# A four-layer residual kernel on one core: the ordering copy moved behind the x1 store, K pieces moved up by one channel, and the last two channels' rows handed over inside SBUF

## The chip, the core and the metric

The kernel runs on 1 core of a Trainium2 chip. The time is device microseconds of one execution, median of several runs. Engines are named as in the profile: PE (matmul), PEld (weight load), DVE (VectorE), ACT (ScalarE), POOL (GpSimd), SP (SyncE); SPq, ACTq and POOLq are their queues, from which DMAs are issued.

## What is computed

Four residual layers on `x` of shape (128, 64, 1024), float32 (batch, channel, time):

```
x = x + L0(x, length)       # a long convolution per channel; K comes from 64 complex modes; masked by length
x = x + L1(x, A1, B1, id1)  # low-rank adapter: (x @ B[id].T) @ A[id].T, rank 16, 8 adapters
x = x + L2(x, A2, B2, id2)  # the same with 64 adapters
x = x + L3(x, W, bias, id3) # 64 x 64 mixing of the channels, weights and bias by subject
```

L0 in full: `y = irfft(rfft(u * mask) * rfft(K))[:L] + u * mask * D`, then `y * mask`, with `K[h, l] = 2 Re sum_n Cs[h, n] exp(dtA[h, n] l)`.

## The kernel before

The program has three stages, and all engines meet between them.

**Setup** (`setup_stage`) makes constants, the tables for the first eight channels of K, and turns the small adapter table A1 and B1.

**The channel stage** (`channel_stage`) walks the 64 channels, eight to a turn (index `i`, and `u` 0 to 7 in it, `h = 8i + u`). For a channel, PE turns the next channel's x (`turn`, eight transposes, L187) and then does 42 matmuls (L1065) of the current one against Toeplitz pieces of K: a low half, a high half, and a common part. ACT and DVE split the turned x into high and low fp16 parts (`high_x`, `high_sum`, `low_x`), ACT copies the common part out of PSUM (`copy_common`, L853), DVE adds it to the high half (L1031) and writes both halves over x where the mask is set (L1013, L1035). ACT then stores the finished channel to the DRAM tensor `x1_rows` (`store_x1`, L846), one channel behind the common copy. Eight slots `x_slot` hold x; SP reloads a slot seven channels ahead once its store has landed (L723), and loads the Toeplitz pieces three channels ahead (L179, L180).

Two jobs run beside this. The first makes K for the next eight channels in pieces: `k_turns_u` and `k_turns_v` on DVE in `u` 6 and 7, `k_decay` on ACT in 6 and 7, `k_trig` on ACT in `u` 1, `k_combine` in 1 and `k_tables` in 2 on DVE, `k_products` on PE behind channel `u` 2, `k_first` in 3, `k_high` and `k_low` in 4, and eight stores of the result on SP in 5 (`store_k`, L344), for whose landing SP waits before it goes on. The second runs in turns 1 to 4 and takes a group of eight adapters in every four channels: SP loads B and A (L767, L768) into `bsel` and `outt`; ACT puts A in order (`by_k`, L883, here called the ordering copy); PE turns B (`turn_b`, L1112, behind `u` 0 and 4), turns A (L1138, behind 1 and 5) and joins them with A1 (L1146, behind 2 and 6). `turn_b` behind `u` 4 waits for `k_low`, because both use the same PSUM bank. Turns 1 to 3 are a loop, turns 5 to 7 are written out.

Every engine executes its instructions in program order, so the order in `body` is the order on the engine. On ACT in `u` 0 and 4 of a grouped turn it is: `high_x`, `high_sum`, (`k_high`), ordering copy with its wait for the load, `copy_common`, `store_x1`. SP is as strict: it waits for the store of channel `h - 1` in iteration `h`, and the next load of a group is issued in `u` 2 and 6, behind these waits.

**The pair stage** (`pair_stage`) reads `x1_rows` back as 64 pairs of batches (128 rows: two batches by 64 channels), one load of 512 KB each (`load_x1`, L368), and applies the three other layers. PE's order there is L1373 (transposes), L1392, L1419, L1386, L1431, L1401 and L1402. POOL clears small tiles (L1259 to L1262), copies the adapters (`bsel`, L1251; `mp`, L1286) and gathers A rows. The loads of the first three pairs are issued by SP at the end of the channel stage, once every channel's store has landed.

## Time and profile before

| | us |
|---|---|
| median of 3 runs | 787.24 (786.22 to 790.58) |
| the profiled execution | 788.08 |
| its span on the core | 786.3 |
| PE busy | 717.3 (91%) |
| DVE, ACT, POOL busy | 577.4, 430.4, 381.6 |
| busy share of the 16 DMA engines | 0.8 or more in most of the 40 slices |

The span divides into the setup (0 to 36 us), the channel stage (36 to 503) and the pair stage (503 to 786). PE's busy time is modelled and pipelined, so the idle rows and the distance between equal pieces of work say more than the 91%. A wait of several semaphores is put down to the one that came last.

### The profile page before, as it was taken

The page shows a single profiled execution, that of the slowest core. Times are in us where ns is not written, and L with a number is a line of the kernel's source. Part 1 is how long each engine was busy: PE and PEld are TensorE (multiplying, and loading weights), DVE is VectorE, ACT ScalarE, POOL GpSimd, SP SyncE. Part 2 cuts the span into 40 slices and gives each one's busy share as a digit, 9 for nine tenths or more (in the row PEclk, how much of TensorE's full clock was granted, in tenths as well). Part 3 has the DMA queues.
Part 4 walks back from the last instruction along what each step waited for, and adds up shares of the span by engine and source line. Part 5 has one row for each costly group of instructions (what it writes and reads, how often), then busy time and mean ns, then how long its engine had stood idle before and what let it go on. Part 6 is the DMA issues. An engine that isn't in the chain of part 4 may idle for free.

```text
span 786.3 us, 19415 instructions
## 1 busy us (share of the span) xinstructions
PE 717.3 (91%) x6624; PEld 542.2 (69%) x6624; DVE 577.4 (73%) x1109; ACT 430.4 (55%) x743; POOL 381.6 (49%) x679
## 2 busy tenths in 40 slices
PE   2299979979899999899989999499999999999997
PEld 2277767857677687677767777377776777777774
DVE  7677885755787668577776666278888888888885
ACT  5444444543653654553643333158777777777775
POOL 1000188888882000004766700267667676766672
PEclk9599998989999999999999999779999999999999
DMA  6487898799899889889898895579999999999974
GB/s 212 118 267 228 273 323 282 226 308 321 254 317 313 277 282 315 299 250 307 267 310 282 251 346 206 216 248 322 317 306 315 309 323 315 321 314 306 330 261 159
DMA packets 122235, 220.03 MB, mean 280 GB/s; under 512 B 20738, under 2 KB 80706, under 8 KB 122178
## 3 DMA queue, kind: packets, MB, share of 16 engines
q1 hardware_dynamic: 103026, 166.56, 66.5%
q10 hardware_dynamic: 9936, 33.59, 10.8%
q0 software_dynamic: 9216, 19.15, 7.9%
q8 instruction: 31, 0.51, 0.2%
q14 instruction: 26, 0.21, 0.1%
HBM read 146.35 MB, written 72.91 MB: 279 GB/s over the span
## 4 chain that ended last, share of the span: by engine, by line
PE 66%; DMA 14%; DVE 5%; SPq 4%; issue 3%; ACT 2%; POOL 1%; POOLq 0%; ACTq 0%; DVEq 0%
PE ps L1065 27%; PE ps L1386 10%; PE ps L1373 7%; DMA outt<-in_L_cond_A 7%; PE ps L1419 5%; DMA x_rows<-xt 5%; PE ps L187 5%; PE ps L1402 3%; PE ps L1401 3%; PE ps L1392 2%; SPq L344 1%; PE ps L1431 1%; DMA d_rows<-khl 1%; SPq L180 1%; PE ps L308 1%
## 5 line engine op out<-in xcount | busy, mean ns | idle before, releaser
L1065 PE MATMUL ps<-toep,xTh 128*128 128x512 f16 (+3 forms) x1024 | 215.1, 306 | 2.6 <-issue 2.6
L1065 PE MATMUL ps<-toep,xTl 128*128 128x512 f16 (+3 forms) x512 | 149.4, 305 | 0.0
L1065 PEld LDWEIGHTS ps<-toep,xTh 128*128 128x128 f16 x1024 | 99.3, 100 | 57.3 <-issue 8.3
L811 POOL DMA_INDIRECT gnow<-g_rows,idx_g x64 | 58.6, 916 | 146.0 <-DMA g_rows<-g_out 119.8
L787 POOL DMA_INDIRECT wnow<-in_L_cond_weights,idx_w x64 | 61.8, 965 | 104.0 <-DVEq L1001 86.9
L1031 DVE TENSOR_TENSOR ps<-ps,common 128x512 f32<-128x512 f32 x64 | 44.6, 698 | 91.8 <-ACT common L853 91.6
L1256 POOL DMA_INDIRECT asel<-a_rows,idx_a x64 | 72.2, 1128 | 76.5 <-PE ps L1402 73.5
L1251 POOL COPY bsel<-bt 128x256 f16 x256 | 92.7, 405 | 3.1 <-issue 2.9
L1341 DVE TENSOR_TENSOR xTl<-ps,xTh 128x1024 f16<-128x1024 f32 x64 | 78.3, 1224 | 13.2 <-ACT xTh L1300 9.2
L1065 PE MATMUL ps<-diff,xTh 128*128 128x256 f16 x512 | 87.3, 273 | 0.0
L210 DVE TENSOR_TENSOR xTl<-ps,xTh 128x1024 f16<-128x1024 f32 x64 | 77.6, 1212 | 0.0
L853 ACT ACTIVATE common<-ps 128x256 f32<-128x256 f32 x64 | 24.3, 380 | 96.0 <-PE ps L1065 95.9
L1300 ACT ACTIVATE xTh<-ps 128x1024 f16<-128x1024 f32 x64 | 65.4, 1022 | 11.8 <-PE ps L1373 11.8
L1065 PE MATMUL ps<-diff,xTl 128*128 128x256 f16 x256 | 69.8, 273 | 0.0
L1065 PEld LDWEIGHTS ps<-toep,xTl 128*128 128x128 f16 x512 | 51.0, 100 | 26.8 <-issue 2.9
L194 ACT ACTIVATE xTh<-ps 128x1024 f16<-128x1024 f32 x64 | 65.3, 1021 | 0.0
L200 ACT ACTIVATE xSh<-xS 128x256 f16<-128x256 f32 x64 | 26.7, 417 | 51.3 <-DVE xS L209 48.7
L1419 PE MATMUL ps<-bsel,xTh 128*128 128x64 f16 x1024 | 54.6, 195 | 0.0
L1419 PEld LDWEIGHTS ps<-bsel,xTh 128*128 128x128 f16 x1024 | 53.0, 99 | 0.9
L1419 PE MATMUL ps<-bsel,xTl 128*128 128x64 f16 x512 | 52.7, 195 | 0.0
L1314 ACT ACTIVATE outt<-ps,bias_t 128x1024 f32<-128x1024 f32 x32 | 35.7, 1115 | 30.7 <-PE ps L1402 30.7
L209 DVE TENSOR_TENSOR xS<-ps,xS 128x256 f32<-128x256 f32 x64 | 26.9, 420 | 33.9 <-ACT xTh L194 33.6
(226 smaller groups left out, 1729.7 us busy)
## 6 DMA issues: line engine op xcount, KB each, us to landing
toep<-k_rows SPq DMA_DIRECT2D x64, 384.0 KB, 6.5
diff<-d_rows SPq DMA_DIRECT2D x64, 384.0 KB, 8.6
xt<-in_x SPq DMA_DIRECT2D x32, 512.0 KB, 5.0
x_rows<-xt ACTq DMA_DIRECT2D x32, 512.0 KB, 5.0
xt<-x_rows SPq DMA_DIRECT2D x32, 512.0 KB
out_dram<-outt SPq DMA_DIRECT2D x32, 512.0 KB
out_dram<-diff SPq DMA_DIRECT2D x32, 512.0 KB, 7.6
toep<-x_rows SPq DMA_DIRECT2D x24, 512.0 KB, 6.8
```

What stands on the lines that cost most here:

```text
L194: nc.scalar.activation(m.xTh[:, u % 2, :, :], m.turned, ACT.Copy).then_inc(m.xTh_ready, 1)
L210: V.tensor_tensor(m.xTl[:, u % 2, :, :], m.turned, m.xTh[:, u % 2, :, :], ALU.subtract).then_inc(m.xTl_ready, 1)
L787: gp.indirect_dma_start(m.wnow[:, v, :], None, w_src, bass.IndirectOffsetOnAxis(ap=m.idx_w[:, q:q + 1], axis=0)).then_inc(w_gathered[v // ...
L811: gp.indirect_dma_start(m.gnow[:, v, :], None, m.g_rows, bass.IndirectOffsetOnAxis(ap=m.idx_g[0:64, q:q + 1], axis=0)).then_inc(g_gathered ...
L1065: last = PE.matmul(out, xs[x_part], rhs(part), start=start and k == 0, stop=stop and k == 2)
L1251: GP.tensor_copy(m.bsel[:, u % 2, n, :, :, :].rearrange("p s j r -> p (s j r)"), table[:, bass.ds(ids[n], 1), :, :, :].rearrange("p o s j ...
L1256: gp.indirect_dma_start(m.asel[:, p % U, :], None, m.a_rows, bass.IndirectOffsetOnAxis(ap=m.idx_a[:, p:p + 1], axis=0)).then_inc(a_gathere ...
L1300: S.activation(m.xTh[:, u % 2, :, :], psT, ACT.Copy).then_inc(x1Th_ready, 1)
L1341: V.tensor_tensor(m.xTl[:, u % 2, :, :], psT, m.xTh[:, u % 2, :, :], ALU.subtract).then_inc(x1Tl_ready, 1)
L1373: last = PE.transpose(psT[:, j, :], x1_slot(m, u)[:, j * P:(j + 1) * P], ident[:])
L1386: PE.matmul(o, w[:, bass.ds(p, 1), :].rearrange("p o d -> p (o d)"), xp[:, u % U, cut], start=(k == 0), stop=False)
L1419: done = PE.matmul(psZ, xT[:, u % 2, j, :], m.bsel[:, u % 2, :, b, j, :], start=(j == 0 and k == 0), stop=(j == J - 1 and k == 2))
```

## The change

In the channel stage the ordering copy goes behind `copy_common` and `store_x1` on ACT. `k_trig` and `k_combine` go to `u` 0, `k_tables` to `u` 1, `k_decay` of `dv` from `u` 6 to 5, `k_turns_v` from 7 to 6. Turns 5 and 6 become a loop; so turn 6 also does the turns and decays of a ninth block, whose parameters are zeros appended to `par`. In the setup, DVE's two copies of the turned A1 go up, and the mask down behind them. At the end of the channel stage, SP loads channels 0 to 61 of the first three pairs as soon as channel 61 is stored, and takes channels 62 and 63 of these pairs by small transfers (two rows of 4 KB each) from the SBUF tiles in which they were made; the last store no longer holds the end of the stage, and the pair stage waits for the parts by `x1_parts` and for the last store by `last_stored`.

```diff
@@ setup, vector
                 k_combine(nc, m, dve, 0)
                 k_tables(nc, m, dve, 0)
-                V.tensor_scalar(m.mask[:], iota_t, m.lenf[:, 0:1], None, ALU.is_lt).then_inc(mask_ready, 1)
+                dve.wait_ge(a_high, 1)
+                turned = blocks(4).rearrange("p k t -> p t k")
+                V.tensor_copy(a1f.rearrange("p (t k) -> p t k", k=J), turned).then_inc(m.a1_copied, 1)
                 k_first(nc, m, dve, 0, 6)
                 k_low(nc, m, dve, 0, 6)
+                V.scalar_tensor_tensor(at[:, 1, :]...).then_inc(a_low, 1)
+                V.tensor_scalar(m.mask[:], iota_t, m.lenf[:, 0:1], None, ALU.is_lt).then_inc(mask_ready, 1)
                 low_x(nc, m, dve, 0, 0)
                 k_turns_u(nc, m, dve, 1)
                 k_turns_v(nc, m, dve, 1)
@@ turns
-            for i in range(GROUPED + 1, TURNS - 1):
-                body(i, make_k=True, start_k=i < TURNS - 2)
+            with eng.Fori(GROUPED + 1, TURNS - 1) as i:
+                body(i, make_k=True, start_k=True)
@@ channel stage, sync, its end
-                for u in range(XU):
-                    sp.wait_ge(x1_stored[u], 16 * (TURNS + (1 if u == XU - 1 else 0)))
-
-                for p in range(3):
-                    load_x1(m, sp, p, p)
+                for u in range(XU - LATE):
+                    sp.wait_ge(x1_stored[u], 16 * TURNS)
+
+                for p in range(EARLY):
+                    for b in range(2):
+                        sp.dma_start(x1_slot(m, p)[H * b:H * b + H - LATE, :], m.x1_rows[2 * p + b, 0:H - LATE, :]).then_inc(m.x1_parts[p], 16)
+                for h in range(H - LATE, H):
+                    sp.wait_ge(low_ready, h + 1)
+                    sp.wait_ge(x1_ready, h + 1)
+                    for p in range(EARLY):
+                        sp.dma_start(x1_slot(m, p)[h:P:H, :], x_slot(m, h % XU)[2 * p:2 * p + 2, :]).then_inc(m.x1_parts[p], 16)
+                sp.wait_ge(x1_stored[XU - 2], 16 * TURNS)
@@ channel stage, scalar
-                        if make_k and u == 1:
+                        if make_k and u == 0:
                             k_trig(nc, m, act, i + 1)
...
-                        if start_k and u == 6:
+                        if start_k and u == 5:
                             act.wait_ge(m.tables_ready, i + 2)
                             k_decay(nc, m, i + 2, m.dv, 0, m.decay_v_ready)
...
-                        if group and u % U == 0:
-
-                            act.wait_ge(a_loaded, 16 * g)
-                            S.activation(by_k..., nat_a..., ACT.Copy).then_inc(a_ordered, 1)
                         if not (first and u == 0):
                             copy_common(h - 1, first and u < 2)
                         if not (first and u < 2):
                             store_x1(h - 2, (u - 2) % XU)
+                        if group and u % U == 0:
+
+                            act.wait_ge(a_loaded, 16 * g)
+                            S.activation(by_k..., nat_a..., ACT.Copy).then_inc(a_ordered, 1)
@@ channel stage, vector
+                        if make_k and u == 0:
+                            k_combine(nc, m, dve, i + 1)
                         if make_k and u == 1:
-                            k_combine(nc, m, dve, i + 1)
-                        if make_k and u == 2:
                             k_tables(nc, m, dve, i + 1)
...
                         if start_k and u == 6:
                             k_turns_u(nc, m, dve, i + 2)
-                        if start_k and u == 7:
                             k_turns_v(nc, m, dve, i + 2)
@@ pair stage, sync
-                for p in range(3, XU - 1):
+                for p in range(EARLY - 1):
+                    sp.wait_ge(m.x1_parts[p], 16 * (2 + LATE))
+                    sp.sem_inc(m.x1_loaded[p], 16)
+
+                sp.wait_ge(m.last_stored, 32)
+                for p in range(EARLY, XU - 1):
                     load_x1(m, sp, p, p)
+                sp.wait_ge(m.x1_parts[EARLY - 1], 16 * (2 + LATE))
+                sp.sem_inc(m.x1_loaded[EARLY - 1], 16)
```

Here `EARLY, LATE = 3, 2`, `XU = 8`, `H = 64`, `TURNS = 8`.

How the instructions stand on two engines. First ACT in a grouped turn, `u` 4 and 5, before. In the names, `outt` in L883 is both the loaded A and the ordered A, `x_rows` is `x1_rows`.

```order
L200 ACTIVATE xSh<-xS 128x256
L325 ACTIVATE khl<-ps 64x128 x2
L883 ACTIVATE outt<-outt 128x1024
L853 ACTIVATE common<-ps 128x256
L846 DMA x_rows<-xt 128x1024
L193 ACTIVATE xS<-ps 128x256
L194 ACTIVATE xTh<-ps 128x1024
L200 ACTIVATE xSh<-xS 128x256
L853 ACTIVATE common<-ps 128x256
L846 DMA x_rows<-xt 128x1024
L891 ACTIVATE bt<-ps 128x8x128
```

The same place on ACT after the change (line numbers are ten or so higher).

```order
L203 ACTIVATE xSh<-xS 128x256
L328 ACTIVATE khl<-ps 64x128 x2
L863 ACTIVATE common<-ps 128x256
L856 DMA x_rows<-xt 128x1024
L897 ACTIVATE outt<-outt 128x1024
L196 ACTIVATE xS<-ps 128x256
L197 ACTIVATE xTh<-ps 128x1024
L203 ACTIVATE xSh<-xS 128x256
L258 ACT_TABLE_LOAD
L258 ACTIVATE k_dv<-step,par 128x32 x8
L863 ACTIVATE common<-ps 128x256
L856 DMA x_rows<-xt 128x1024
```

The ordering copy moved behind one common copy and one store, and a table load with eight small activations moved ahead of the next common copy and the next store.

Second, SP at the end of the channel stage and the start of the pair stage, before.

```order
L179 DMA toep<-k_rows 128x2x768
L180 DMA diff<-d_rows 128x4x384
L368 DMA xt<-x_rows 128x1024 x3
L719 UNCONDITIONAL_BRANCH
L1212 UNCONDITIONAL_BRANCH
L368 DMA xt<-x_rows 128x1024
L368 DMA toep<-x_rows 128x1024 x3
```

And after; `x1l` are the tiles of channels 62 and 63.

```order
L182 DMA toep<-k_rows 128x2x768
L183 DMA diff<-d_rows 128x4x384
L781 DMA xt<-x_rows 62x1024 x6
L786 DMA xt<-x1l 2x1024 x6
L722 UNCONDITIONAL_BRANCH
L1221 UNCONDITIONAL_BRANCH
L371 DMA xt<-x_rows 128x1024
L371 DMA toep<-x_rows 128x1024 x3
```

Three loads of 512 KB became six of 62 rows and six of two rows, all ahead of the end of the stage.

## Rows read from the trace of the kernel before

**Rows 1.** Waits of PE in the channel stage, 36 to 500 us: us, times, longest

```profile
PE ps L1112 <- DVE khl L333: 8.5, 3, 3.6
PE ps L308 <- DVE k_tv L296: 5.5, 5, 3.0
PE ps L1065 <- ACT common L853: 3.2, 1, 3.2
PE ps L187 <- DVE xSl L213: 2.8, 4, 1.3
```

**Rows 2.** Chain that ended last, one undisturbed channel, 445 to 525 us: start, us, what

```profile
457.07 0.87 PE ps L187 x8
457.94 5.22 PE ps L1065 x42
```

**Rows 3.** Timeline of PE: start us, us, line, operation, count, idle before and its releaser

```profile
117.83 1.97 PE L308 MATMUL ps<-k_tv,u_all 128*128 128x64 f32 x8 [2.96 <-DVE k_tv L296]
...
167.54 1.97 PE L187 MATMUL ps<-ident,xt 128*128 128x128 f32 x8 [0.91 <-DVE xSl L213]
...
175.76 1.04 PE L1138 MATMUL ps<-ident,outt 128*128 128x128 f32 x8
...
201.11 1.09 PE L1112 MATMUL ps<-ident,bsel 128*128 128x128 f32 x8 [3.59 <-DVE khl L333]
...
209.82 1.04 PE L1138 MATMUL ps<-ident,outt 128*128 128x128 f32 x8
...
517.83 0.63 PE L1392 MATMUL ps<-qt,mp 128*128 128x128 f32 x2
```

**Rows 4.** Timeline of ACT, two ordering copies and what follows the second

```profile
162.72 1.06 ACT L883 ACTIVATE outt<-outt 128x1024 f32<-128x1024 f32 x1 [10.04 <-DMA outt<-in_L_cond_A]
...
195.10 1.06 ACT L883 ACTIVATE outt<-outt 128x1024 f32<-128x1024 f32 x1 [4.18 <-DMA outt<-in_L_cond_A]
...
198.51 0.42 ACT L200 ACTIVATE xSh<-xS 128x256 f16<-128x256 f32 x1 [0.75 <-DVE xS L209]
198.78 0.34 ACTq L846 DMA_DIRECT2D x_rows<-xt  x1
...
205.83 1.28 ACT L255 ACT_TABLE_LOAD   x1
207.12 1.81 ACT L255 ACTIVATE k_dv<-step,par 128x32 f32<-128x32 f32 x8
```

**Rows 5.** Timeline of SP's queue, from the x load in `u` 4 to the A load

```profile
203.55 0.73 SPq L723 DMA_DIRECT2D xt<-in_x  x1
...
212.52 0.41 SPq L179 DMA_DIRECT2D toep<-k_rows  x1
...
216.38 0.61 SPq L768 DMA_DIRECT2D outt<-in_L_cond_A  x1
```

**Rows 6.** The A loads (tile `outt`, SP), 80 to 320 us: time to landing

```profile
DMA to landing us min/median/max: 7.6/8.7/10.5
```

**Rows 7.** Timeline of DVE: the end of the setup, the end of a slow `k_tables`

```profile
34.38 1.20 DVE L644 SCALAR_TENSOR_TENSOR asel<-ps,asel 128x1024 f16<-128x1024 f32 x1
...
117.06 0.71 DVE L296 TENSOR_TENSOR k_tv<-k_tv,k_dv 128x256 f32<-128x256 f32 x1
```

**Rows 8.** Chain that ended last, end of the channel stage

```profile
500.93 1.98 DMA x_rows<-x1l
...
503.02 3.64 DMA xt<-x_rows
```

**Rows 9.** Timeline of POOL, start of the pair stage

```profile
505.02 0.20 POOL L1259 MEMSET qt<- 128x128 f32 x1 [47.59 <-POOLq L719]
...
516.97 0.35 POOL L1286 COPY mp<-g_pairs 64x32 f32<-64x32 f32 x2
```

**Rows 10.** Busy time by stretch: us, PE, PEld, DVE, ACT, POOL, clock, DMA share, GB/s

```profile
285.90:347.40 61.50, 57.99 (x491) 45.83 (x490) 40.95 (x70) 30.81 (x64) 0.00 (x0) 0.97 0.87 284
347.40:397.60 50.20, 49.86 (x411) 38.67 (x410) 36.93 (x66) 24.89 (x56) 26.80 (x32) 1.00 0.89 277
```

More of the change, by code:

```diff
@@ L30 @@
 KP = E // 2
+EARLY, LATE = 3, 2
 A_SCALE = 64.0
@@ L103, in storage @@
     m.khl = sb("khl", [P, 2, KP, TC], F16)
-    m.par = sb("par", [P, 4, H], F32)
+    m.par = sb("par", [P, 4, H + E], F32)
     m.step = sb("step", [P, 2, TC], F32)
@@ L136, in storage @@
     m.x1_loaded = [sem(f"x1_loaded{u}") for u in range(XU)]
+    m.x1_parts = [sem(f"x1_parts{u}") for u in range(EARLY)]
+    m.last_stored = sem("last_stored")
     m.a_stored = sem("a_stored")
@@ L456, in _ @@
             def _(gp):
+                gp.memset(m.par[:, :, H:H + E], 0.0)
                 gp.memset(m.k0add[:], 0.0).then_inc(k0_cleared, 1)
@@ L476, in _ @@
                 act.wait_ge(packed_turned, 1)
-                S.activation(par[:, 0:2, :], ps[:, 7, 0:2 * H].rearrange("p (n h) -> p n h", n=2), ACT.Copy).then_inc(m.par01_ready, 1)
+                S.activation(par[:, 0:2, 0:H], ps[:, 7, 0:2 * H].rearrange("p (n h) -> p n h", n=2), ACT.Copy).then_inc(m.par01_ready, 1)
                 act.wait_ge(m.par01_ready, 1)
@@ L619, in _ @@
                 dve.wait_ge(packed_turned, 2)
-                V.tensor_copy(par[:, 2:4, :], ps[:, 6, 0:2 * H].rearrange("p (n h) -> p n h", n=2)).then_inc(m.par_ready, 1)
+                V.tensor_copy(par[:, 2:4, 0:H], ps[:, 6, 0:2 * H].rearrange("p (n h) -> p n h", n=2)).then_inc(m.par_ready, 1)
                 dve.wait_ge(const_made, 3)
@@ L633, in _ @@
                 k_tables(nc, m, dve, 0)
-                V.tensor_scalar(m.mask[:], iota_t, m.lenf[:, 0:1], None, ALU.is_lt).then_inc(mask_ready, 1)
+                dve.wait_ge(a_high, 1)
+                turned = blocks(4).rearrange("p k t -> p t k")
+                V.tensor_copy(a1f.rearrange("p (t k) -> p t k", k=J), turned).then_inc(m.a1_copied, 1)
                 k_first(nc, m, dve, 0, 6)
                 k_low(nc, m, dve, 0, 6)
+                V.scalar_tensor_tensor(at[:, 1, :].rearrange("p (t k) -> p t k", k=J), turned, A_SCALE,
+                                       at[:, 0, :].rearrange("p (t k) -> p t k", k=J), ALU.mult, ALU.subtract).then_inc(a_low, 1)
+                V.tensor_scalar(m.mask[:], iota_t, m.lenf[:, 0:1], None, ALU.is_lt).then_inc(mask_ready, 1)
                 low_x(nc, m, dve, 0, 0)
@@ L639, in _ @@
                 k_turns_v(nc, m, dve, 1)
-                dve.wait_ge(a_high, 1)
-                turned = blocks(4).rearrange("p k t -> p t k")
-                V.tensor_copy(a1f.rearrange("p (t k) -> p t k", k=J), turned).then_inc(m.a1_copied, 1)
-                V.scalar_tensor_tensor(at[:, 1, :].rearrange("p (t k) -> p t k", k=J), turned, A_SCALE,
-                                       at[:, 0, :].rearrange("p (t k) -> p t k", k=J), ALU.mult, ALU.subtract).then_inc(a_low, 1)
                 dve.wait_ge(m.xS_ready, 1)
@@ L879, in body @@
                             S.activation(a1c[:, 0, :, :], group_turned, ACT.Copy, scale=A_SCALE).then_inc(m.a1_high, 1)
+                        if not (first and u == 0):
+                            copy_common(h - 1, first and u < 2)
+                        if not (first and u < 2):
+                            store_x1(h - 2, (u - 2) % XU)
                         if group and u % U == 0:
@@ L884, in body @@
                                          nat_a.rearrange("p (a k r) -> p k a r", a=8, k=J), ACT.Copy).then_inc(a_ordered, 1)
-                        if not (first and u == 0):
-                            copy_common(h - 1, first and u < 2)
-                        if not (first and u < 2):
-                            store_x1(h - 2, (u - 2) % XU)
                         if group and u % U == 1:
@@ L911, in _ @@
                     cut = slice(half * HALF, (half + 1) * HALF)
-                    act.dma_start(m.x1_rows[:, H - 1, cut], x_slot(m, XU - 1)[:, cut]).then_inc(x1_stored[XU - 1], 16)
+                    act.dma_start(m.x1_rows[:, H - 1, cut], x_slot(m, XU - 1)[:, cut]).then_inc(m.last_stored, 16)
             @block.vector
```

## The prediction

> **What bounds the kernel now.** I first looked at how far apart equal work of PE lies. An undisturbed channel is 0.87 us of transposes and 5.22 us of matmuls, 6.09 us together [rows 2]. 64 of these, with the transposes of the groups (17 times 0.88), eight joins (1.34), seven K products (0.88) and the biases (0.3), are 422 us. The stage took 462.5 us, from 36.4 to 498.9. So PE, which otherwise is the bound, lost 40 us here, 22.6 of them idle and the rest mostly at a lower clock after an idle time: from 201.11 to 209.82 there are 8.71 us [rows 3] for work of 6.97 (a channel and eight transposes), so an idle time of 3.6 us costs 1.7 more behind it. In the pair stage PE has no gap worth naming behind the first pairs, and the change does not touch it there.
>
> Second, who ended the waits [rows 1]. Three kinds matter. I give each with its slow clock, as the excess of the distance between PE's transposes over the undisturbed one. (K) `k_products` waits for `k_tables`: 5.5 us idle in five waits, with the slow clock 7.0 us in turn 1, then 1.4, 0.8, 0.5 and 0.6, together 10.3. (U4) `turn_b` behind `u` 4 waits for `k_low`, which hangs on the ordering copy: 8.5 us idle, 5.7, 3.8 and 4.8 with the clock, together 14.3. (U0) behind `u` 0 PE waits for the common copy and the next channel's split: 1.8, 7.3 and 0.6, together 9.7. The sum is 34.3 of the 40. The grouped turn against the plain one, 61.5 to 50.2 us [rows 10], shows the same: 5.4 more of adapter work, the rest waits.
>
> Third, what stands behind U4 and U0. The ordering copy at 195.10 had waited 4.18 us for the load of A, the one at 162.72 had waited 10.04 [rows 4]. The load takes 7.6 to 10.5 us to land [rows 6]. Its issue hangs on SP's order. For `u` 4: the store of channel `8i`, issued when channel `8i + 1` is done at 175.76 [rows 3], must land, then x, Toeplitz pieces, B and A are issued; A landed at 195.1, 19.3 us later. For `u` 0: the store of channel `8i + 3` at 198.78 [rows 4] must land, then x at 203.55, eight K stores and their landing, Toeplitz at 212.52, A at 216.38 [rows 5], landed at 226.9, 28.1 us after that store.
>
> **What the change does, part by part.**
>
> *Ordering copy behind common copy and store.* It removes the wait for A from the common copy. But the next `high_x` still stands behind it. In U4, PE waits for `k_low`, behind `low_x` of the next channel: A's landing, the copy (1.06), `high_x` (1.3), then DVE's 3 us. Before, DVE also had the high half of the channel before in between, now done early. The end moves from 6.0 us after the landing (201.11 less 195.07) to about 5.6. So by itself this part gains 0.4 us a wait, not the wait. For U0 it is the same: 167.54 less 162.72 is 4.8, after it 4.45. What it gives beyond that is indirect: the stores of channels `8i - 2` and `8i + 2` go out about 4 us earlier, SP's next burst of loads (1.8 MB) is out before the next store, and that store lands sooner. Bounds for this on the `u` 4 load: nothing, and 1.3 us of 19.3; I take 0.4 (18.9), since the burst is only moved.
>
> *K pieces up.* `k_tables` ended at 117.77 [rows 7] in turn 1, in `u` 2, just when PE asked. In `u` 1 it ends 6 us earlier, or 3 if its instructions take 1.2 instead of 0.4 us, as they do beside a busy POOL. K waits go to nothing. But in a grouped turn this time is not all gained: the load for `u` 4 is tied to the end of channel `8i + 1`, not to PE's place, so a PE that comes 7 us earlier waits for `k_low` instead. Turn 1 had no U4 wait before and gets one. Only the 1.15 us of turns 5 and 6 are free of this.
>
> *Decay ahead of the store in `u` 5.* This works against the rest. When the A of `u` 4 lands late, ACT is late in `u` 5, and now a table load (1.28) and eight activations (1.81) [rows 4] stand before the common copy and the store of channel `8i + 3`. Before, the store went 3.7 us after the landing (198.78 less 195.07). Now it goes at 0.3 (split, 198.51) less 0.4 for the earlier start, plus 3.1: some 6.3. From there 28 us lead to the A of the next `u` 0. Bounds: with the old 28.1 that A lands 34.4 us after the one of `u` 4; with a store that meets an empty queue (1.98 us to land instead of 4.6, [rows 8] has the 1.98) and K stores that land in 2 instead of 3.5 us, 30.5. I take 32.5, near the middle, because there is a row for either end.
>
> *Where PE is then.* `turn_b` of `u` 4 comes 5.6 after the landing; to the end of the next channel's work 8.7 (slow clock), then 14.4 to the start of the next turn's channel 0: 28.7. PE asks for the second split 7.05 us later, at 35.75. It is there at 32.5 + 4.45 = 36.95. So U0 is 1.2 us idle, a little under what brings the slow clock (1.3 us idle cost 0.3 more, 1.9 cost 1.9 more). I count 0.2 for the clock in two turns and 1.9 in one.
>
> *Sum of the channel stage.* Before 34.3. After: U4 is wanted 21.5 us behind the end of channel `8i + 1` (three channels, transposes, a join and K products, without waits) and there at 18.9 + 5.6, so four times 3.0 idle and 1.9 clock, 19.6. U0 in turns 2 to 4 three times 1.2, plus 2.3 clock, 5.9. U0 of turn 1 as before, 1.8: turn 0 has the turns of both tables and A1's low part in `u` 6 on DVE, which delays the first split by 1.7 us, but this overlaps the same wait. K none. Together 27.3, gain 7.0.
>
> [...]
>
> *Setup.* DVE ended it at 35.58 [rows 7]; with its two copies in time in which it waited for PE, ACT is last at about 35.2. Gain 0.4, bounds 0 and 0.8. The mask costs nothing there, 0.75 us of DVE that are moved, not added.
>
> *End of the channel stage.* The last store was issued at 500.93 and landed 1.98 later, then the first pair loaded for 3.64 us [rows 8]. Now the six large loads are issued at 496.5 to 500, the small ones of the last channel at 501 to 502.4. Such a transfer has no row; below it lies nothing but its issue (0.4), above it the 1.98 of 256 KB; I take 1.98. PE could start at 503.5 instead of 506.7. But POOL is next: it starts 2.06 us behind the meeting of the engines (505.02) and needs until 517.32 to have `mp` of the first pair, and PE used it at 517.83 [rows 3, 9]. So PE gets the 0.5 us of slack and what the meeting moves (502.96 to 502.4), 1.0 us; bounds 0 and 3.2. The longer SP list at the start of the pair stage is covered, pair 3 is wanted only at 522.
>
> *The loop.* Turn 6 gets 5 us on ACT and 3 on DVE, in turns where both idle half the time (24.9 of 50.2 us busy on ACT [rows 10]); nothing.
>
> Sum: 7.0 + 0.4 + 1.0 = 8.4 us. The profiled execution took 788.08 for a span of 786.3, 0.84 over the median. 788.08 less 8.4 is 779.7, against the median 778.9; I say **779.0**.
>
> **Rivals.** *The store is late in full (R1), same.* The chain keeps its 28.1 us behind the later store. Then U0 is 3.1 us idle and 1.9 clock in turns 2 to 4, 15 us instead of 5.9. The gain shrinks from 8.4 to -0.7: 787.9. For it: three traced chains took 28.3, 28.1 and 26.8 us, and DMA is at 0.87 to 0.89 [rows 10]. [...] Against it: the burst that now leaves before the store.
>
> *The queues relax (R2), faster.* U0 idle 0, the `u` 4 load 1 us sooner: U4 15.6, U0 1.8 and 0.6, K none, 18.0; gain 16.3 + 1.4: 769.5.
>
> *Slower (R3).* R1 with the `u` 4 load at the 19.9 us that turn 1 had instead of 18.9. It is one mechanism, a decay ahead of the store on an ACT that is late, and it decides from about 29 us between that store and A's landing. U4 grows by 1.0 each, U0 to 5.0 + 0.9: after the sum is 23.6 + 17.7 + 1.8, 43.1, a loss of 8.8 less 1.4: 794.6.
>
> *The handover gives nothing or costs (R4).* POOL holds the first pair fully; then 780.0, no case of its own.
>
> **Chances.** The forecast and what lies around it (775 to 783) 0.45, R2 and between 0.2, R1 and its surroundings 0.25, R3 0.1. A measurement tells about 0.5%, 3.9 us, from no change: 783.3 is the bound. Faster 0.65, same 0.25, slower 0.10. The range takes in most of R1 and of R2: 771 to 789.
>
> **What would show it.** K waits gone from PE's list. PE's waits for `k_low` four times at about 3 us, turn 1 included. The store of channel `8i + 3` 6.3 us behind A's landing, and that landing to the next A 30.5 to 34.4. Turn distance in grouped turns 61 to 64 us. First transposes of the pair stage about 4.6 us behind the last matmul, and a wait for POOL's `mp`. I am wrong if A lands so early that ACT never waits for it, or if U0 is over 3 us idle.

## The result and the profile after

The changed kernel takes 809.4 us, median of 4 executions (807.01 to 812.21), against 786.73 (785.77 to 790.58). The ratio is 1.027, with a 95% interval of 1.0231 to 1.0309: 2.7% slower. The prediction said 779.0, faster, with a range of 771 to 789. The ratios here and below leave out two executions that stood far from the rest of their kernel, one of 1914.81 us with the loads split and one of 820.34 with the new handover alone.

The page of the kernel after: the busy tenths of PE and of the DMA engines in 40 slices.

```profile
PE   2399998989979969999999995059999999999997
...
DMA  6487899889898897899898973169999999999974
```

Slices 25 and 26 (of 20 us each) are the meeting of the two stages. PE is at 5 and 0 there, and the DMA engines, at 6 to 9 from slice 3 to slice 39 otherwise, are at 3 and 1. So PE waits, and DMA is not full while it waits. PE's first transposes of the pair stage say for how long:

```profile
527.94 1.97 PE L1389 MATMUL ps<-ident,xt 128*128 128x128 f32 x8 [33.44 <-SPq L1240]
```

Before, they came at 506.70 after 7.82 us. The profiled executions close as a ledger. They are 807.01 and 788.08, 18.9 us apart. The handover lost 33.44 less 7.82, 25.6 us. Setup and channel stage gained 4.4 us (last matmul at 494.50 against 498.88). The pair stage, from its first transposes to the end of the span, gained 2.3 (277.3 against 279.6). 25.6 less 4.4 less 2.3 is 18.9. So there are two questions: why the handover took 25.6 us more, and why the channel stage gave only 4.

The chain that ended last in the kernel after, around the handover (start, us, what). It answers to [rows 8].

```profile
489.37 2.59 DMA x_rows<-x1h
...
492.05 0.28 SPq L781
...
493.90 3.13 SPq L781
...
497.08 5.71 SPq L781
...
502.83 4.78 SPq L781
...
507.71 4.73 SPq L786
...
514.14 13.72 DMA xt<-x1l
...
527.94 1.98 PE ps L1389 x8
```

The six loads of 62 rows begin at 492.05, earlier than forecast. But from the fourth on an issue takes 3 to 6 us instead of 0.3 to 0.9. I read this as SP held up by what it handed over before, since 248 KB at the rate below take 4.7 us, about as long as one such issue. The small transfers come behind that, at 507.71 to 515.2. The one that completes pair 0, issued at 514.14, takes 13.72 us to land. The view of DMA activity from 495 to 527 us shows what the engines did meanwhile (tenths of the mean share of 16 engines, then GB/s):

```profile
DMA  5418111111111111111111111111111111117787
GB/s 200 169 51 335 54 54 56 49 49 54 56 51 51 51 56 51 51 56 51 51 51 56 51 51 56 51 51 51 56 51 51 56 51 51 51 56 154 251 205 200
DMA packets 844, 2.60 MB, mean 81 GB/s; under 512 B 81, under 2 KB 81, under 8 KB 844
```

A flat 49 to 56 GB/s, where the same engines move over 300 elsewhere, at a share of 0.13 from 504 to 520 us, near 2 of 16. Six loads of 248 KB are 1.52 MB, and at 54 GB/s they take 28 us. The small transfers are handed over when about half of this is still to be moved, and pair 0 is complete only when it is over.

### The profile page after: what moved, and what is told of

Read it like the earlier page. It is cut to its first block, busy times and chain, and to the rows that moved or that the text cites. A ratio compares the mean times of both kernels' runs of the same rounds, so it can differ in the third digit from the quotient of the medians.

```text
span 805.2 us, 19743 instructions
## 1 busy us (share of the span) xinstructions
PE 708.2 (88%) x6624; PEld 537.9 (67%) x6624; DVE 577.4 (72%) x1116; ACT 435.3 (54%) x760; POOL 381.9 (47%) x680
## 4 chain that ended last, share of the span: by engine, by line
PE 62%; DMA 16%; SPq 7%; DVE 4%; issue 3%; ACT 2%; POOL 0%; POOLq 0%; ACTq 0%; DVEq 0%
PE ps L1074 24%; PE ps L1402 10%; DMA outt<-in_L_cond_A 8%; PE ps L1389 7%; PE ps L1435 5%; PE ps L190 5%; DMA x_rows<-xt 4%; PE ps L1418 3%; PE ps L1417 3%; SPq L781 2%; DMA xt<-x1l 2%; PE ps L1408 2%; DMA d_rows<-khl 2%; SPq L347 1%; PE ps L1447 1%
## 5 line engine op out<-in xcount | busy, mean ns | idle before, releaser
L1074 PE MATMUL ps<-toep,xTh 128*128 128x512 f16 (+3 forms) x1024 | 212.4, 303 | 2.3 <-DMA diff<-d_rows 1.6
L1389 PE MATMUL ps<-ident,xt 128*128 128x128 f32 x256 | 35.1, 283 | 36.7 <-SPq L1240 33.4
L190 PE MATMUL ps<-ident,xt 128*128 128x128 f32 x256 | 37.9, 297 | 25.2 <-DVE xSl L216 15.6
L1389 PEld LDWEIGHTS ps<-ident,xt 128*128 128x128 f32 x256 | 31.1, 146 | 43.1 <-SPq L1240 33.7
```

The costliest lines, as they stand in the source:

```text
L190: last = nc.tensor.transpose(m.turned[:, j, :], x_slot(m, u)[:, j * P:(j + 1) * P], m.ident[:])
L1074: last = PE.matmul(out, xs[x_part], rhs(part), start=start and k == 0, stop=stop and k == 2)
L1389: last = PE.transpose(psT[:, j, :], x1_slot(m, u)[:, j * P:(j + 1) * P], ident[:])
```

## The experiments

Each ratio is against the kernel before, run beside it on the same chip, with its 95% interval. "Gap" is from the last matmul of the channel stage to the first transposes of the pair stage. "Turns 1 to 4" is the time of the four grouped turns in the profiled execution (the first transposes of turn 1 to those of turn 5). Each kernel has one profiled execution. The five with the channel stage of before took 256.2 to 260.4 us for these turns, the three with that of after 251.6 to 259.0, and in any other turn they differ by 2.6 us at most. So the ratios of several executions decide on small things and the traces on where time goes, and a difference of a few us in one trace shows nothing.

| kernel | ratio | gap, us | turns 1 to 4, us |
|---|---|---|---|
| before | 1 | 7.8 | 256.6 |
| after | 1.027 (1.0231 to 1.0309) | 33.4 | 253.2 |
| after, loads split 48 + 14 | 0.9987 (0.995 to 1.0025) | 9.3 | 251.6 |
| after, old handover | 0.9944 (0.991 to 0.9978) | 7.8 | 259.0 |
| before, new handover | 1.0338 (1.0263 to 1.0414) | 33.6 | 256.5 |
| before, first loads 62 + 2 rows | 1.0349 (1.0288 to 1.0411) | 27.9 | 256.2 |
| before, first loads 61 + 3 rows | 840.98 us, one execution | 56.8 | 257.7 |
| before, first loads 60 + 4 rows | 793.8 us, one execution | 11.1 | 260.4 |
| old handover, ordering copy back | 0.9948 (0.991 to 0.9987) | 7.4 | 256.4 |
| old handover, decay back | 0.9812 (0.9746 to 0.9878) | 7.4 | 251.5 |
| old handover, K pieces back | 0.9954 (0.9916 to 0.9992) | 7.3 | 256.2 |
| old handover, group loads a channel sooner | 0.9768 (0.9702 to 0.9833) | 7.4 | 240.9 |
| decay back and group loads sooner | 0.9626 (0.9573 to 0.9679) | 7.7 | 229.3 |
| the same, handover of one pair, 48 + 14 | 0.9613 (0.9535 to 0.9691) | 4.6 | 228.0 |

**The loads split.** The shape of the six loads is the one thing changed:

```diff
                     for b in range(2):
-                        sp.dma_start(x1_slot(m, p)[H * b:H * b + H - LATE, :], m.x1_rows[2 * p + b, 0:H - LATE, :]).then_inc(m.x1_parts[p], 16)
+                        for c, e in ((0, 48), (48, H - LATE)):
+                            sp.dma_start(x1_slot(m, p)[H * b + c:H * b + e, :], m.x1_rows[2 * p + b, c:e, :]).then_inc(m.x1_parts[p], 16)
...
-                    sp.wait_ge(m.x1_parts[p], 16 * (2 + LATE))
+                    sp.wait_ge(m.x1_parts[p], 16 * (4 + LATE))
```

> The kernel after, with one edit: each of the six loads of 62 rows is issued as one of 48 rows and one of 14. T1 (a load of 62 rows moves on only two of the 16 DMA engines; the trace of after moves 1.5 MB at 51 to 59 GB/s in 28 us at a DMA share of 0.1): 48 and 14 rows use 14 to 16 engines, the idle time ahead of the pair stage's first transposes falls from 33.4 us to 8 or less, the time to 783 to 785. T2 (the small transfers out of the SBUF tiles are the slow ones; the last took 13.7 us to land): the idle time stays over 15 us, the time over 790. T3 (reading rows back while the stores still run is slow, whatever the shape): nothing changes, 807 to 812.

Measured: 0.9987, and the gap fell from 33.4 to 9.3 us. PE's first transposes in this kernel:

```profile
501.48 1.75 PE L1390 MATMUL ps<-ident,xt 128*128 128x128 f32 x7 [9.28 <-SPq L1241]
```

And the end of its chain, from the last large loads to PE:

```profile
494.95 0.42 SPq L782
...
495.48 0.58 SPq L787
...
497.21 4.19 DMA xt<-x1l
```

SP's queue alone keeps the DMA engines busy for a share of 0.903 of 16 from 496 to 498 us, and moves 0.43 MB in these 2 us, of which the small transfers are 0.05 at most. That is 14.4 engines, inside the 14 to 16 that T1 expected of 48 and 14 rows, where the loads of 62 rows had 0.13, 2.1 engines. T2 and T3 are out: the small transfers are as they were, the reads run beside the stores as before, and 24.2 of the 25.6 us are back. It is a little over the 8 us that T1 allowed, and so is the time (786.44 us, where T1 said 783 to 785). Twelve large issues and then six small ones take SP until 498.7, and the small one that completes pair 0, issued at 497.21, lands 4.19 us later.

**The handover undone, and the handover alone.** In one kernel SP's end of the channel stage and its start of the pair stage are those of before; in the other they are those of after, and all else is before.

```diff
-                for u in range(XU - LATE):
-                    sp.wait_ge(x1_stored[u], 16 * TURNS)
...
+                for u in range(XU):
+                    sp.wait_ge(x1_stored[u], 16 * (TURNS + (1 if u == XU - 1 else 0)))
+                for p in range(3):
+                    load_x1(m, sp, p, p)
```

> The kernel after, with the end of the channel stage and the start of the pair stage as before: SP waits for all stores and then loads the first three pairs with 128 rows each. T1 (the whole loss is in the handover; the rest gains what the end of the last matmuls shows, 498.9 less 494.5 is 4.4 us, 0.5 of it in the setup): 781.5 to 783.5. T4 (part of the loss comes from the channel stage, whose loads of A now take 11.7 us for channel 0 of a turn): 786 or more.

> The kernel before, with the handover alone. T1: the loss of the handover by itself, 33.4 less 7.8 is 25.6 us, so 811 to 813, above the kernel after. T4: under 800. If the order of the channel stage matters for it (fewer transfers in flight), between.

Measured: 0.9944, that is 4.4 us of 786.7 (1.7 to 7.1), as T1 said, and 1.0338, that is 27 us slower (21 to 33), with the gap of 33.6 us. The whole loss is in the handover. The rest of the change is a small gain.

**The shape by itself.** Here nothing is loaded early and nothing comes out of SBUF. The rows of the first loads differ, and with them the sign that a pair is there: SP gives it itself, behind its issues of pairs 3 to 6.

```diff
                 for p in range(3):
-                    load_x1(m, sp, p, p)
+                    for b in range(2):
+                        for c, e in ((0, 62), (62, H)):
+                            sp.dma_start(x1_slot(m, p)[H * b + c:H * b + e, :], m.x1_rows[2 * p + b, c:e, :]).then_inc(m.x1_parts[p], 16)
...
                 for p in range(3, XU - 1):
                     load_x1(m, sp, p, p)
+                for p in range(3):
+                    sp.wait_ge(m.x1_parts[p], 64)
+                    sp.sem_inc(m.x1_loaded[p], 16)
```

> The kernel before, in which only the shape of the first three loads differs: once all stores have landed, each pair is loaded from DRAM as two times 62 rows and two times 2 rows, nothing early and nothing out of SBUF. T1: 1.5 MB at some 54 GB/s take 28 us instead of the 3.6 of the first pair; PE has the first pair after a third of it, but the loads of pairs 3 to 6 and the 2-row ones queue behind, so 796 to 815. T2 and T3: no loss, 786 to 788, since nothing here comes out of SBUF tiles or runs beside stores.

Measured: 1.0349, gap 27.9 us. The DMA activity in it from 504 to 527 us:

```profile
DMA  0011111111111111111111111111111111167999
GB/s 0 0 50 50 50 50 43 57 57 57 43 57 57 43 57 57 43 57 57 43 57 57 50 50 57 50 50 57 50 50 57 57 43 57 57 121 235 328 385 392
```

The same plateau, with no stores beside it and all rows written. It ends, and the next loads (128 rows) run at 328 GB/s and more at once. SP's twelve issues take 19.3 us here (with 60 rows, below, 4.6):

```profile
503.68 19.34 SPq L780 DMA_DIRECT2D xt<-x_rows  x12
...
523.94 3.37 SPq L369 DMA_DIRECT2D toep<-x_rows  x3
```

SP's sign for pair 0 comes at 527.35, behind all of them, and PE starts at 527.41. So the gap of 27.9 us is SP held up in its list, not the landing of pair 0, whose rows were issued first. In the kernel after it was the landing: there SP had issued everything by 515.7 and PE started at 527.94.

**Which row counts.** The same edit with 61 and with 60 in place of 62.

> The kernel before; the first three pairs are loaded as 61 and 3 rows of each batch, after all stores. T1 in its general form (a load is spread over as many DMA engines as the largest number up to 16 that divides its rows): 61 is prime, so one engine, 1.5 MB at half the 54 GB/s, 56 us; first transposes some 30 us later than with 62 rows or (if the order of the rows' loads lets pair 0 through first) 20 us later, time 840 or more. If the rule is another (whatever is no multiple of 16 goes to two engines): as with 62 rows, 812 to 818.

> The same with 60 and 4 rows. T1 in its general form: 60 is 4 times 15, so 15 engines, no loss: 785 to 792, and the first transposes 7 to 9 us behind the last matmul. If whatever is no multiple of 16 goes to two engines: as with 62 rows, 812 to 818.

The first transposes with 61 rows, and what the DMA engines moved from 504 to 550 us:

```profile
555.87 0.90 PE L1379 MATMUL ps<-ident,xt 128*128 128x128 f32 x3 [56.77 <-SPq L1236]
```

```profile
DMA packets 317, 1.23 MB, mean 27 GB/s; under 512 B 18, under 2 KB 18, under 8 KB 316
```

The first transposes with 60 rows:

```profile
514.02 0.90 PE L1379 MATMUL ps<-ident,xt 128*128 128x128 f32 x3 [11.10 <-SPq L1236]
```

How many engines were busy can be read from the DMA share of 16 (last but one number) in a stretch in which only these loads and the small ones beside them ran, for 62, 61 and 60 rows:

```profile
505.00:523.00 18.00, 0.00 (x0) 0.00 (x0) 0.00 (x0) 0.00 (x0) 0.00 (x0) 0.50 0.13 52
```

```profile
506.00:549.00 43.00, 0.00 (x0) 0.00 (x0) 0.00 (x0) 0.00 (x0) 0.00 (x0) 0.50 0.07 27
```

```profile
508.00:512.00 4.00, 0.00 (x0) 0.00 (x0) 0.00 (x0) 0.00 (x0) 0.00 (x0) 0.50 0.95 231
```

One row fewer than 62 halves the rate, from 54 to 27 GB/s, and two rows fewer take the plateau away. So it is neither the size nor "not a multiple of 16". The shares times 16, with the split loads beside them:

| rows of the loads | stretch, us | DMA share | engines of 16 | GB/s |
|---|---|---|---|---|
| 62 and 2 | 505 to 523 | 0.13 | 2.1 | 52 |
| 61 and 3 | 506 to 549 | 0.07 | 1.1 | 27 |
| 60 and 4 | 508 to 512 | 0.95 | 15.2 | 231 |
| 48 and 14, out of 62 | 496 to 498 | 0.90, SP's queue | 14.4 | 215 |

So T1's general form holds for the row counts that were run: it said one engine for 61 rows and 15 for 60, after the two of 62, and 1.1, 15.2 and 2.1 were measured. Two engines for whatever is no multiple of 16 would be a share of 0.13 for 60 rows, and a split by powers of two, four engines, 0.25. For other row counts nothing is shown. With one or two engines at work it is 26 to 27 GB/s for each; the 15 moved 231 in all. SP is held up with 61 rows too: from the fourth issue on every second one, that of the three rows, takes 6.8 to 8.8 us, where with 60 rows none of the twelve takes over 0.36.

With 60 rows the gap is 11.1, over the 7 to 9 expected, and so is the time of its one execution (793.8, where 785 to 792 was expected). The rest of the gap is SP's list. After the last store it issues twelve loads, from 507.05 to 511.6, meets the other engines and issues pairs 3 to 6 until 513.9, and only then gives pair 0's sign, at 513.95.

**The channel stage, part by part.** Four kernels, each with the old handover and one more edit. The first three undo one part; the fourth does something the change didn't do. Shown are the lines that come in; the same lines go out where they stood, the group loads in `u` 2 and 6. Undoing the decay takes `k_turns_v` on DVE back with it, which needs its result, so the two were not tried apart. Undoing the K pieces also takes `k_combine` and `k_tables` back to `u` 1 and 2.

```diff
@@ ordering copy back
+                        if group and u % U == 0:
+                            act.wait_ge(a_loaded, 16 * g)
+                            S.activation(by_k..., nat_a..., ACT.Copy).then_inc(a_ordered, 1)
                         if not (first and u == 0):
                             copy_common(h - 1, first and u < 2)
...
@@ decay back
-                        if start_k and u == 5:
+                        if start_k and u == 6:
                             act.wait_ge(m.tables_ready, i + 2)
                             k_decay(nc, m, i + 2, m.dv, 0, m.decay_v_ready)
...
+                        if start_k and u == 7:
                             k_turns_v(nc, m, dve, i + 2)
@@ K pieces back
-                        if make_k and u == 0:
+                        if make_k and u == 1:
                             k_trig(nc, m, act, i + 1)
...
@@ group loads a channel sooner
+                            if group and u % U == 1:
+                                g = 2 * i - 1 + u // U
+                                if next_group or u < U:
+                                    sp.wait_ge(b_turned, g)
+                                    sp.wait_ge(a_ordered, g)
+                                    load_group(g + 1)
                             if make_k and u == XU - 3:
                                 store_k(m, sp, i + 1)
...
```

> The kernel with the old handover (0.9944 of before), and ACT's ordering copy again ahead of the common copy and the store. By the sum of the prediction this part gives 0.4 us for each of seven waits and earlier stores, so 1 to 3 us are lost: 0.995 to 0.998. T5 (the two loads of A in a turn, each tied to a store's landing, pace the grouped turns, and whatever else is moved only shifts waits between k_products, turn_b behind u 4 and the split behind u 0): 0.991 to 0.998, no difference that can be told, and waits for the common copy behind u 0 come back in place of those for the split.

> The kernel with the old handover, and k_decay of dv in u 6 again, k_turns_v in u 7: the table load and eight activations (3.1 us) no longer stand ahead of the store of channel 8i + 3. By the prediction's chain the A of the next u 0 then lands 3.1 us sooner, the idle time behind u 0, 4 to 5.4 us a turn, falls to 1 to 2, and the kernel is at 0.985 to 0.990. If the idle time behind u 0 stays at 4 us or more, the decay is not its cause, and it is the load's own 11.7 us to landing, in the burst of Toeplitz pieces, x and K stores: 0.992 to 0.997.

> The kernel with the old handover, and k_trig and k_combine in u 1, k_tables in u 2 again. By the prediction's sum the K pieces gain 10.3 us of waits and give 5.3 back in waits of turn_b behind u 4: 5 us slower, 1.000 to 1.002. T5: the 10.3 were slack behind the loads of A in the grouped turns, only 1 to 2 us are free of them: 0.993 to 0.998, and the sum of the idle times of turns 1 to 4 stays at 20 to 28 us.

> The kernel with the old handover, and SP issues a group's loads of B and A one channel sooner, in u 1 and 5 instead of 2 and 6, ahead of the K stores, the Toeplitz pieces and x. A test of T5: A lands 6 us or more sooner, ACT's ordering copy hardly waits for it, the idle time of the grouped turns falls from 20 to 28 us to under 8, and the kernel is at 0.965 to 0.98. Rival T6 (the DMA engines are full in a grouped turn, 284 GB/s at a share of 0.87, so a load that goes out sooner only makes x or Toeplitz pieces later): waits for those appear, the gain is under 4 us, 0.99 or more.

*Ordering copy:* 0.9948, no difference from 0.9944, and the waits only change their names. With it back, PE waits 13.8 us for `k_low` and 4.6 for the common copy in place of 8.3 and none, and 6.5 in place of 17.7 for the next split. The time alone does not decide here, since the 0.995 to 0.998 of the prediction's sum lie in the interval too. *K pieces:* 0.9954, again no difference, and the 1.000 to 1.002 of the prediction's sum lie outside the interval. The waits for `k_tables` that come back are 2.9 us idle, where the kernel before had 5.5. The sum of idle times in turns 1 to 4 is 20.9 us with the K pieces back, 23.3 with the ordering copy back and 24.4 with neither, which is no more apart than traces of one channel stage are. Both agree with T5. *Decay:* 0.9812, so 1.3% or some 10 us come from undoing this alone, more than the 0.985 to 0.990 expected; its interval and that of 0.9944 do not meet. Of the three parts it is the one that costs time. ACT's and SP's timelines in turn 1 show how. First the kernel with the old handover and the decay in `u` 5: ordering copy, table load, store of channel `8i + 3`, SP's x load that waits for this store, A's issue, and the next ordering copy.

```profile
126.95 1.06 ACT L888 ACTIVATE outt<-outt 128x1024 f32<-128x1024 f32 x1 [6.15 <-DMA outt<-in_L_cond_A]
...
130.19 1.28 ACT L256 ACT_TABLE_LOAD   x1
...
132.23 0.34 ACTq L847 DMA_DIRECT2D x_rows<-xt  x1
...
139.44 0.34 SPq L724 DMA_DIRECT2D xt<-in_x  x1
...
151.82 0.56 SPq L769 DMA_DIRECT2D outt<-in_L_cond_A  x1
...
163.93 1.06 ACT L888 ACTIVATE outt<-outt 128x1024 f32<-128x1024 f32 x1 [7.20 <-DMA outt<-in_L_cond_A]
```

And with the decay in `u` 6 again:

```profile
122.77 1.06 ACT L888 ACTIVATE outt<-outt 128x1024 f32<-128x1024 f32 x1 [3.45 <-DMA outt<-in_L_cond_A]
...
125.85 0.34 ACTq L847 DMA_DIRECT2D x_rows<-xt  x1
...
130.55 0.62 SPq L724 DMA_DIRECT2D xt<-in_x  x1
...
143.94 0.38 SPq L769 DMA_DIRECT2D outt<-in_L_cond_A  x1
...
155.57 1.06 ACT L888 ACTIVATE outt<-outt 128x1024 f32<-128x1024 f32 x1 [0.71 <-DMA outt<-in_L_cond_A]
```

From one A to the next it is 37.0 us with the decay ahead of the store and 32.8 without. 2.2 of the 4.2 are the store itself, 5.3 us behind A's landing against 3.1. The other 2.0 come later: the store takes 7.0 us to land instead of 3.7, beside the burst of transfers that SP issued meanwhile, and its x load goes out 7.2 us behind it instead of 4.7. In the next turn it is 35.3 against 31.8 us, and 2.2 are the store again. The idle time behind `u` 0 falls from 4.9, 5.4 and 5.7 us in turns 2 to 4 to 1.4, 0.4 and 5.3. So the cause holds for two turns of three. In the third, ahead of turn 4, the store goes out 4.0 us behind A's landing and takes 5.5 us to land; why is open.

*Group loads sooner:* 0.9768, the largest step, within what T5 said. T5 is right about the pacer, but the idle time of turns 1 to 4 falls to 11.4 us and not under 8. And T6 is right in part, since waits for Toeplitz pieces appear. PE's waits in this kernel:

```profile
PE ps L1065 <- DMA diff<-d_rows: 10.2, 3, 3.9
...
PE ps L1065 <- issue: 3.1, 2, 2.6
...
PE ps L1112 <- DVE khl L334: 1.0, 2, 0.5
```

The waits that hang on A are nearly gone, and new ones stand at `diff`, the Toeplitz pieces of the next turn. SP issues them after the K stores have landed, and the K stores are now issued behind 1 MB of B and A. That led to the next kernel: decay back as well, and the group loads between the issue of the K stores and the wait for them.

```diff
                             if make_k and u == XU - 3:
                                 store_k(m, sp, i + 1)
+                            if group and u % U == 1:
+                                g = 2 * i - 1 + u // U
+                                if next_group or u < U:
+                                    sp.wait_ge(b_turned, g)
+                                    sp.wait_ge(a_ordered, g)
+                                    load_group(g + 1)
+                            if make_k and u == XU - 3:
                                 sp.wait_ge(m.k_stored, 128 * (i + 2))
...
```

> The kernel with the old handover, k_decay of dv in u 6 and k_turns_v in u 7 again, and the group loads one channel sooner, but in u 5 behind the issue of the K stores and ahead of the wait for their landing. With the group loads ahead of the K stores the waits for A were gone, but the Toeplitz pieces, which wait for the K stores, came 2.6 to 3.9 us late behind u 7 or in u 0. T5: these waits go too; idle in the grouped turns under 8 us, 0.965 to 0.973. T6 (the DMA engines are the bound by now): the waits for Toeplitz pieces stay, 0.974 to 0.98.

Measured: 758.43 us median, 0.9626, a little better than the 0.965 to 0.973 of T5, and 3.8 us idle in turns 1 to 4. PE's waits, and turn 3 as a stretch (us, PE, PEld, DVE, ACT, POOL, clock, DMA share, GB/s), which answers to [rows 10]:

```profile
PE ps L1066 <- DMA diff<-d_rows: 3.4, 2, 2.7
...
PE ps L188 <- DVE xSl L214: 1.8, 4, 0.7
...
PE ps L1113 <- DVE khl L334: 0.8, 2, 0.4
```

```profile
204.40:263.00 58.60, 56.91 (x491) 44.82 (x490) 46.58 (x72) 31.02 (x65) 30.91 (x32) 1.00 0.97 325
```

For comparison turn 3 of the kernel after:

```profile
214.80:278.70 63.90, 58.56 (x491) 46.16 (x490) 44.39 (x69) 31.82 (x67) 22.48 (x23) 0.95 0.89 283
```

With 1.7 us idle instead of 5.3 the granted clock of the turn is 1.00 instead of 0.95, and the DMA share is 0.97 at 325 GB/s. So at 0.89 there was still room, and T6 was wrong that the engines were the bound.

**A handover for one pair.** The channel stage of the last kernel, with the new handover for the first pair alone (`EARLY` 1, split loads).

> The same channel stage with the new handover for the first pair alone, its loads split as 48 and 14 rows: four loads and two small transfers instead of twelve and six. With three pairs the split handover left 9.3 us between the last matmul and the first transposes, the small transfers waiting for SP to issue (0.47 us each) and 4.2 us to land. If that is the reason: 4.5 to 6 us here instead of 7.4, and then PE waits for POOL's mp, which caps the gain at 1 us. If the small transfers are slow by themselves: 8 us or more. The time: within 0.3% of the kernel beside it either way.

Measured: 0.9613, the same as beside it. The gap is 4.63 us, so the small transfers are not slow by themselves. Of the 4.65 us between the two gaps, 2.9 are that the last small transfer of pair 0 is issued 2.1 us behind the last matmul instead of 5.0, and 1.7 that it is there after 2.5 us instead of 4.2. And behind it PE waits for POOL:

```profile
472.03 1.97 PE L1389 MATMUL ps<-ident,xt 128*128 128x128 f32 x8 [4.63 <-SPq L1242]
```

```profile
484.24 0.77 PE L1408 MATMUL ps<-qt,mp 128*128 128x128 f32 x2 [0.86 <-POOL mp L1302]
```

From the first transposes to the end of the span it is 285.6 us here and 277.4 in the kernel beside it. So PE began 7.0 us earlier and ended 1.2 us later. The 8.2 us more are 3.7 us idle and 4.5 busy. Idle are 13.0 us instead of 9.3, with further waits for `mp`, 3.5 us in six places. And the same 3008 matmuls keep PE busy for 272.5 us instead of 268.1: in the first 50 us the granted clock is 0.83 instead of 0.91.

## Why the prediction was wrong, point by point

**End of the channel stage: the step that failed.** The prediction said: "Now the six large loads are issued at 496.5 to 500, the small ones of the last channel at 501 to 502.4 [...] PE could start at 503.5 instead of 506.7." It priced the small transfers with care, from both sides, and gave the large ones no price at all. It took for granted that 62 rows load like 128. They load at 54 GB/s on two engines (a share of 0.13 of 16), the term was -25.6 us instead of +1.0 (bounds 0 and 3.2), and this alone turns the forecast around. The small ones were over their upper bound of 1.98 us as well, 2.5 and 4.2 us where the large loads were well spread. No rival had it. R4, "the handover gives nothing or costs", was priced by POOL at 780.0 and called no case of its own; it was the place, with the wrong mechanism and no price for a loss. A trace of before had no row for a load of 62 rows, and by the prediction's own rule such an operation needs a bound on both sides.

The mechanism that it did describe shows up when the shape is mended and SP's list kept short: gap 4.6 us as forecast, then a wait for POOL's `mp`. That the gap agrees to 0.1 us is partly luck, as the small transfer took longer than was put in.

**K waits.** Right: there are none left in PE's list of waits in the kernel after, which answers to [rows 1].

```profile
PE ps L190 <- DVE xSl L216: 15.6, 5, 5.3
...
PE ps L1121 <- DVE khl L336: 4.8, 3, 3.7
PE ps L1121 <- DMA bsel<-in_L_cond_B: 2.2, 1, 2.2
```

The slow instructions that the prediction allowed for beside a busy POOL are in the trace of before: one of `k_tables` (L291) takes 1.23 us at 115.59, while POOL runs L800 from 115.34 to 116.68, and 0.29 in the median of its seven; one of `k_combine` (L276) takes 1.38 at 239.37, beside POOL's L806 from 239.05 to 240.47, and 0.41 at 175.09, beside POOL's gathers.

**U4 and U0.** Both sizes were off, in opposite directions. U4 was to be four times 3.0 us idle; it was 3.7, 0.4, 0 and 0.7. U0 was to be 1.2 us in turns 2 to 4; it was 4.0, 5.3 and 4.6, of the kind that the text named ("if U0 is over 3 us idle"). The waits moved from one place to the other, because what fixes them is the distance from one A to the next:

```profile
124.24 1.06 ACT L897 ACTIVATE outt<-outt 128x1024 f32<-128x1024 f32 x1 [3.98 <-DMA outt<-in_L_cond_A]
...
127.48 1.28 ACT L258 ACT_TABLE_LOAD   x1
128.78 0.95 ACT L258 ACTIVATE k_dv<-step,par 128x32 f32<-128x32 f32 x4
129.53 0.34 ACTq L856 DMA_DIRECT2D x_rows<-xt  x1
```

The next one:

```profile
159.41 1.06 ACT L897 ACTIVATE outt<-outt 128x1024 f32<-128x1024 f32 x1 [6.22 <-DMA outt<-in_L_cond_A]
```

The store went 5.3 us behind A's landing (forecast 6.3). From it to the next A it was 29.9 us, where the prediction had taken 26.2 from bounds of 24.2 and 28.1. So the distance was 35.2, not 32.5, and over the upper bound of 34.4. In the next two turns it was 34.7 and 36.6, with 29.4 and 31.0 from the store on.

The prediction put the difference on how long the store takes to land, 1.98 to 4.6 us. It took 5.3, 3.6 and 2.9 us in the three turns, outside these bounds in one. Two other terms were mis-sized. The load of A took 12.0, 11.6 and 11.9 us from issue to landing, where [rows 6] have 10.5 at most, and in the second and third turn there were 14.0 and 14.7 us from the x load's issue to A's, where [rows 5] have 12.8. What makes them longer is not shown.

The 4.6 us were no landing time either. In [rows 4] and [rows 5] the store is issued at 198.78 and the x load at 203.55. But the trace of before has that store landed 2.6 us after its issue, at 201.4, and SP had the burst behind the store before it still to issue:

```profile
200.17 0.34 SPq L723 DMA_DIRECT2D xt<-in_x  x1
...
202.56 0.79 SPq L180 DMA_DIRECT2D diff<-d_rows  x1
```

So in two of the three turns before, the x load waited for SP's own list and not for this store, and a faster landing alone would have brought nothing forward. Beside R1, a store late in full with 28.1 us behind it, the size is a little over.

**The decay.** Its direction was right ("This works against the rest"), its size wasn't. Undoing it gives some 10 us, where 5.9 us of U0 were all that the sum had charged.

**The sum of setup and channel stage.** Forecast 7.4, measured 4.4 in the profiled execution and 4.4 (1.7 to 7.1) by the ratio with the old handover. That the two agree so well is luck: the trace with the old handover has the same channel stage and ends it at 500.6, later than before. In parts, in the profiled execution: setup 0.5 (forecast 0.4); turn 0 longer by 1.0, with a wait of 1.4 us for a split, which is not there with the decay back; turns 1 to 4 shorter by 3.4; turns 5 and 6 by 1.7, where 1.15 were forecast; turn 7 nothing. With 33.4 us of gap no size here could have mattered. A slip beside it on which nothing rests: by the prediction's own terms (four times 0.88 and two joins of 1.34) a turn's adapter work is 6.2 us, not 5.4.

**Chances.** Slower had 0.10, all of it on R3, a mechanism inside the channel stage.

## What to carry to other kernels

A transfer whose shape changes is a new operation, even when its bytes hardly change: if the trace has no row with that number of rows, price it from both sides, and price the row counts beside it. Here 60 rows moved at 231 GB/s, 62 at 54 and 61 at 27, and the early start with 62 rows lost 25.6 us. And when waits that stand in several places all hang on one periodic load, moving work around them renames them; find what issues the load, and move that.

## What the runs showed of the hardware

- Loads issued by SP with 62 rows of 4 KB moved at 54 GB/s, with 61 rows at 27; 60, 48 + 14 and 128 rows had no such plateau. The DMA share of 16 engines was 0.13 and 0.07, and 0.95 with 60 rows, 0.90 with 48 + 14.
- Behind the loads of 62 rows four of SP's issues took 3.1 to 5.7 us each instead of 0.3 to 0.9 (up to 8.8 with 61 rows), and a transfer of 8 KB took 13.7 us to land, where it took 4.2 and 2.5 behind well-spread loads.
- With A's load issued sooner the DMA engines ran at a share of 0.97 and 325 GB/s for a whole turn, and the granted clock of that turn was 1.00.
- Before the store of channel `8i + 3` the table load takes 1.28 us and the next activation begins 0.02 us behind it (127.48, 128.78), as in [rows 4].
